# Expert rows weighted at their slots and added to x by gathering transfers, context added by a transfer, one shared group first

## The chip, the cores and the metric

The kernel runs on one core of a Trainium2 chip, in one launch. The metric is its time in microseconds (us), the median of the runs. Five engines work side by side, each through its own queue in order: TensorE (PE, with its weight loads as PEld), VectorE (DVE), ScalarE (ACT), GpSimd (POOL) and SyncE (SP), which issues most transfers. Where one engine needs another's result, it waits for a semaphore. Indirect and adding transfers are issued by GpSimd.

## What is computed

A decoder layer with three residual blocks on x of 16 x 128 tokens by 256 features, all in float32 with layer norms ahead of each block:

```python
x = x + moe(_layernorm(x))                 # routed experts and a shared expert
x = x + cross_attention(_layernorm(x), ctx_2048)
x = x + ffn(_layernorm(x))                 # 1-bit weights, 8-bit rows

# moe: two of E = 8 experts per token, C = 192 slots per expert
probs = jax.nn.softmax(xn @ W_gate, axis=-1)
topw, topi = jax.lax.top_k(probs, TOP_K)
xg = xpad[dispatch]                                   # rows gathered to slots
out = jax.vmap(_mlp)(xg, Wg, Wd, Ng, Nd)
wslot = wpad[dispatch, jnp.arange(E)[:, None]]
routed = jnp.zeros((T + 1, H), xf.dtype).at[dispatch.reshape(-1)].add((wslot[..., None] * out).reshape(-1, H))[:T]
return (routed + shared).reshape(B, S, H)

# cross attention, per batch of 128 tokens
p = jax.nn.softmax(scores, axis=-1)
h = (t_x - mu) * jax.lax.rsqrt(var + LN_EPS) * ln_gamma + ln_beta
h = jax.nn.relu(h)
w_t = jnp.einsum('ol,blt->bot', out_w, h) + out_b[None, :, None]
return w_t + input2                                   # input2 is the context
```

Each linear layer of moe and ffn rounds its rows to 8 bits by the largest absolute value of a row, and its weights to -1, 0, 1 by their mean absolute value. The down projections need the row's sum of squares and largest value first.

## The kernel before, in words

x lies in SBUF as `x_sb`, 16 tiles of 128 tokens by 256. The orders of all queues are written by hand.

*Routing.* VectorE finds the two experts and the slot of each token (`slot_f`), TensorE turns that into a table of tokens by slot (`slot_tok`), and GpSimd gathers the centred rows of 1536 slots from DRAM, 12 transfers of 128 rows (L499).

*Expert stage.* Seven groups of four tiles run through a software pipeline, `for n in range(NGR + 2)`, in which round n works on group n (here), prepares the rows of n + 1 (ahead), scales the hidden rows of n - 1 (back) and multiplies down n - 2 (last). `FIRST = SG // 2` is 2, so the groups are shared, shared, expert, expert, expert, shared, shared. On VectorE a round multiplies the gate into the hidden rows at L888, which is once per round. The expert weights are rounded by VectorE (`round_weights`, L736) and have a constant taken off by ScalarE (`less_magic`, L1164) in rounds 0 and 1, and are clipped a round later (L742). GpSimd takes one power -1/2 per round (L505). Expert rows are scaled (L924) and written to DRAM (`y_dram`, L444). Shared rows are added to x (L921).

*Attention stage.* Pairs of batches run through `for p in range(-1, NP + 2)`, NP = 8: ahead is p + 1, here p, back p - 1, last p - 2. For the pair ahead, GpSimd has gathered two rows of each token into `yg` (`gather`, L515, four transfers per pair, 32 in all, issued three rounds ahead and waited for with `y_here`), VectorE adds them with the token's weight (L1043, four per pair), takes the statistics (L1059 to L1065), GpSimd gives 1/sqrt (L597), and ScalarE normalises (L1315, `xln`). For the pair here TensorE forms theta, phi, g and the scores, VectorE the maximum (L1072), ScalarE the Exp (L1307), and GpSimd adds the context to x (L593). For the pair behind VectorE divides by the row sum (L1023), TensorE transposes (L1532) and multiplies (L1552, tx). For the last VectorE and GpSimd finish the norm (L1010 to L1014, L587, L1030), ScalarE takes relu, TensorE projects (L1562) and VectorE adds to x (L1101, xout). The feed-forward weights are summed, rounded and clipped in rounds 0 to 7, one per round.

*Feed-forward stage.* `ffn_step(n)` works on pair n with the same kind of pipeline. Up matmuls are L1444, the pair's row centring is L531 on GpSimd, down matmuls L1473. Steps -2 and -1 stand at the head of attention rounds 8 and 9, and step 0 follows after round 9.

## Time and profile before

| | us |
|---|---|
| runs | 332.1, 332.61, 338.09 |
| median | 332.61 |
| the profiled execution | 332.37 |
| its span, first to last instruction | 330.1 |

| engine | busy us | share of the span |
|---|---|---|
| TensorE | 203.4 | 62% |
| VectorE | 235.3 | 71% |
| ScalarE | 211.8 | 64% |
| GpSimd | 145.4 | 44% |

The profile is that of one execution. Times are counted from the span's start. "L1043" is line 1043 of the kernel. A row of the timeline has its start, its length in us, engine, line and operation, output and inputs, their shapes, how many instructions are merged in it, and in brackets how long the engine had been idle and what ended that.

### The profile page before, as it was taken

To read this page: it belongs to the slowest core of one execution; us is meant where nothing else is said; L and a number is where in the kernel's file an instruction comes from. 1 tells how busy PE (TensorE), PEld (TensorE's weight loads), DVE (VectorE), ACT (ScalarE), POOL (GpSimd) and SP (SyncE) were. 2 spreads that over 40 slices of the span, in tenths; PEclk is the share of its full clock that TensorE was granted. 3 is DMA by queue.
4 is the path that set the end of the run, shared out by engine and by line. 5 is a ranking of instruction groups with operands and counts; after the bars stand their busy time and mean duration, and the time that the engine had idled before them with its cause. 6 is when DMAs were issued, how large, how long until landed. Compare 5 with 4: busy or idle time off the path is not lost. (4 is left out here: it accounts for less than half of the span.)

```text
span 330.1 us, 4201 instructions
## 1 busy us (share of the span) xinstructions
PE 203.4 (62%) x1106; PEld 120.0 (36%) x1106; DVE 235.3 (71%) x659; ACT 211.8 (64%) x458; POOL 145.4 (44%) x263
## 2 busy tenths in 40 slices
PE   0950444355557425675994978853765877777953
PEld 0210433233434203443752654531221444443532
DVE  4569677989887645668889899654276888888442
ACT  1478769887888614486365557410254999799773
POOL 5640276001111176865574322035318677768330
PEclk9995555557776755599596767765575999799779
DMA  6999789700033132344642500000000010000011
GB/s 170 359 344 321 160 222 280 242 0 0 3 103 131 66 96 72 99 85 68 93 61 56 76 2 1 0 0 2 1 0 0 17 34 33 17 33 33 16 34 48
DMA packets 24776, 27.87 MB, mean 84 GB/s; under 512 B 3889, under 2 KB 21809, under 8 KB 24753
## 3 DMA queue, kind: packets, MB, share of 16 engines
q1 hardware_dynamic: 22640, 21.81, 22.3%
q0 software_dynamic: 2112, 5.79, 9.2%
q8 instruction: 9, 0.15, 0.2%
q14 instruction: 15, 0.11, 0.1%
HBM read 21.79 MB, written 5.80 MB: 84 GB/s over the span
## 5 line engine op out<-in xcount | busy, mean ns | idle before, releaser
L1444 PE MATMUL bank<-row_region,work_region 128*128 128x512 bf16 x128 | 37.5, 446 | 7.3 <-DVE work_region L953 5.1
L515 POOL DMA_INDIRECT raw_region<-expert_rows,tok_slot x32 | 31.4, 981 | 16.7 <-issue 8.2
L1354 PE MATMUL bank<-ident,work_region 128*128 128x128 f32 x56 | 15.2, 448 | 29.1 <-ACT work_region L1121 29.1
L1224 ACT ACTIVATE work_region<-bank,work_region 128x512 f32<-128x512 f32 x32 | 21.9, 687 | 14.2 <-PE bank L1444 8.9
L953 DVE TENSOR_TENSOR work_region<-bank,work_region 128x512 f32<-128x512 f32 x32 | 21.9, 690 | 11.8 <-ACT work_region L1224 10.9
L505 POOL TENSOR_TENSOR m<-m,minus_half 128x4 f32<-128x4 f32 x7 | 7.8, 1108 | 47.6 <-DVE m L905 47.5
L1444 PEld LDWEIGHTS bank<-row_region,work_region 128*128 128x128 bf16 x128 | 13.1, 110 | 27.6 <-issue 15.4
L1473 PE MATMUL bank<-row_region,work_region 128*128 128x256 bf16 x128 | 19.1, 299 | 5.8 <-DVE work_region L964 3.4
L499 POOL DMA_INDIRECT work_region<-centred_rows,slot_tok x12 | 13.0, 1080 | 21.7 <-DVE slot_tok L823 18.3
L1307 ACT ACTIVATE work_region<-bank,work_region 128x256 f32<-128x256 f32 x32 | 14.7, 472 | 11.0 <-DVE work_region L1072 11.0
L1354 PEld LDWEIGHTS bank<-ident,work_region 128*128 128x128 f32 x56 | 8.1, 204 | 34.8 <-ACT work_region L1121 34.8
L1286 ACT ACTIVATE work_region<-bank 128x512 f32<-128x512 f32 x16 | 9.3, 597 | 17.4 <-PE bank L1532 17.4
L1230 ACT ACTIVATE work_region<-work_region,magic 128x1024 f32<-128x1024 f32 x16 | 19.6, 1231 | 0.8 <-POOL work_region L567 0.8
L958 DVE TENSOR_REDUCE work_region<-work_region 128x1 f32<-128x1024 f32 x16 | 19.4, 1216 | 0.3
L531 POOL TENSOR_TENSOR work_region<-x_sb,work_region 128x512 f32<-128x512 f32 x8 | 8.3, 1040 | 22.3 <-issue 11.4
L1043 DVE SCALAR_TENSOR_TENSOR x_sb<-raw_region,tok_w,x_sb 128x256 f32<-128x256 f32 x32 | 13.3, 474 | 5.0 <-POOLq L523 4.2
L1121 ACT ACTIVATE work_region<-work_region,magic,m 128x256 f32<-128x256 f32 x28 | 14.6, 591 | 3.6 <-DVE m L711 3.6
L1235 ACT ACTIVATE work_region<-work_region 128x1024 bf16<-128x1024 f32 x16 | 16.7, 1045 | 0.0
L1473 PEld LDWEIGHTS bank<-row_region,work_region 128*128 128x128 bf16 x128 | 12.8, 106 | 10.5 <-DVE work_region L964 4.2
L1532 PE MATMUL bank<-ident,work_region 128*128 128x128 f32 x64 | 13.7, 385 | 4.2 <-DVE work_region L1023 4.2
L1562 PE MATMUL bank<-work_region,out_w 64*128 64x256 f32 x32 | 13.2, 498 | 4.8 <-ACT work_region L1291 4.3
L971 DVE SCALAR_TENSOR_TENSOR work_region<-bank,work_region,x_sb 128x256 f32<-128x256 f32 x16 | 7.7, 480 | 11.9 <-PE bank L1473 11.9
(253 smaller groups left out, 619.8 us busy)
## 6 DMA issues: line engine op xcount, KB each, us to landing
digit_region<-in_L_ffn_w_dram SPq DMA_DIRECT2D x3, 1024.0 KB, 12.9
centred_rows<-row_region SPq DMA_DIRECT2D x1, 2080.0 KB, 15.8
x_sb<-in_x_dram SPq DMA_DIRECT2D x4, 512.0 KB, 8.0
digit_region<-in_x_by_feature_dram SPq DMA_DIRECT2D x4, 512.0 KB, 8.6
raw_region<-in_L_attn_Wg_dram SPq DMA_DIRECT2D x1, 2048.0 KB, 13.3
work_region<-in_ctx_dram SPq DMA_DIRECT2D x8, 256.0 KB, 2.7
out_dram<-work_region SPq DMA_DIRECT2D x16, 128.0 KB, 1.7
expert_rows<-raw_region SPq DMA_DIRECT2D x3, 512.0 KB, 3.2
```

Of the source, the lines that this page charges most:

```text
L515: nc.gpsimd.indirect_dma_start(yg[:, k, j, :], None, y_dram, bass.IndirectOffsetOnAxis(ap=tok_slot[:, k, j:j + 1], axis=0)).then_inc(yg_in ...
L953: nc.vector.tensor_tensor(fh[:, j % 4, i * HALF:(i + 1) * HALF], bank[2 * i + 1][:, :], fsg[:, i, :], ALU.mult).then_inc(f_h, 1)
L958: nc.vector.tensor_reduce(fu[:, j // 2 % 2, 1, j % 2:j % 2 + 1], fh[:, j % 4, :], AX.X, ALU.max, apply_absolute_value=True).then_inc(f_ama ...
L1121: nc.scalar.activation(qm[:, n % 2, t, :], xn[:, n % 2, t, :], ACT.Identity, bias=magic[:, 0:1], scale=m1[:, n % 2, 4, t:t + 1]).then_inc( ...
L1224: nc.scalar.activation(fsg[:, i, :], bank[2 * i][:, :], ACT.Silu, scale=fx[:, n % 2, 7, q:q + 1]).then_inc(f_sg, 1)
L1230: nc.scalar.activation(fh[:, j % 4, :], fh[:, j % 4, :], ACT.Identity, bias=magic[:, 2:3], scale=fu[:, j // 2 % 2, 8, j % 2:j % 2 + 1]).th ...
L1235: nc.scalar.activation(fsq[:, j % 2, :], fh[:, j % 4, :], ACT.Square, accum_out=fu[:, j // 2 % 2, 0, j % 2:j % 2 + 1]).then_inc(f_sq, 1)
L1307: nc.scalar.activation(p_sb[:, here % 2, b, c, :], bank[2 + b][:, c * H:(c + 1) * H], ACT.Exp, bias=nmax[:, b, c:c + 1], accum_out=rsum[:, ...
L1354: ins = nc.tensor.transpose(bank[4 + t // 2][:, c:c + P], qm[:, n % 2, t, k * P:(k + 1) * P], ident[:, :])
L1444: ins = nc.tensor.matmul(bank[2 * i + u][:, :], fqT[:, n % 2, q, k, :], up_q[u][:, k, i * HALF:(i + 1) * HALF], start=(k == 0), stop=(k == ...
L1473: ins = nc.tensor.matmul(bank[7][:, j % 2 * H:(j % 2 + 1) * H], fhT[:, j % 2, k * P:(k + 1) * P], down_q[:, k, :], start=(k == 0), stop=(k ...
L1532: ins = nc.tensor.transpose(bank[4 + b][:, d * H + c * P:d * H + (c + 1) * P], p_sb[:, back % 2, b, c, d * P:(d + 1) * P], ident[:, :])
```

## The change

- The experts' scores of each token go to DRAM (`scores_by_token`). GpSimd gathers them back by slot (L536 of the changed kernel), VectorE picks the slot's own expert and multiplies the weight into the scale of the down projection. So expert rows in DRAM are weighted. A row of zeros is added for tokens without a slot.
- The gather of expert rows adds into `x_sb` itself (`compute_op=ALU.add`). A pair's second pass (k = 1) waits for its first. VectorE's L1043 goes.
- The context is added to `x_sb` by an adding transfer from DRAM, not by GpSimd's L593.
- `FIRST = 1`: shared, expert, expert, expert, shared, shared, shared. ScalarE rounds the gate and up weights of the experts ahead of the loop. In round 0 the next group's rows are prepared at its end. The first adding transfers stand ahead of the last two square roots of the loop.
- The division by the row sum moves from VectorE to ScalarE. The norm's product stays in its PSUM bank. The two halves of the output projection go to two banks.
- Feed-forward steps -2 and -1 stand at the end of attention rounds 6 and 7 (on TensorE and ScalarE step -1 after round 8), and step 0 between rounds 8 and 9.
- The transfers of feed-forward weights wait until the expert rows are gathered.

```diff
-        FIRST = SG // 2
+        FIRST = 1
...
+        def ffn_behind(p):
+            return {NP - 2: (-2,), NP - 1: (-1,), NP: (0,)}.get(p, ())
...
+            for g in range(XG):
+                sp.wait_ge(xg_in[g], 16 * G)
             for i, w in enumerate((w1T, w2T, w3T)):
...
+            def add_rows(p, k):
+                pool.wait_ge(e_out, G * (NGR - SG + p // 2 + 1) if p >= 2 * FIRST else G * (p // 2 + 1))
+                if k == 1:
+                    pool.wait_ge(y_added[p], 32)
+                for j in (2 * p, 2 * p + 1):
+                    nc.gpsimd.indirect_dma_start(
+                        x_sb[:, j, :], None, y_dram, bass.IndirectOffsetOnAxis(ap=tok_slot[:, k, j:j + 1], axis=0),
+                        compute_op=ALU.add).then_inc(y_added[p], 16)
+            for n in range(XG):
+                square_root(n)
+                for tile in range(n * G, n * G + G):
+                    nc.gpsimd.indirect_dma_start(
+                        slot_pr[:, tile, :], None, pr_dram,
+                        bass.IndirectOffsetOnAxis(ap=slot_tok[:, tile:tile + 1], axis=0)).then_inc(slot_pr_in[n], 16)
+            for n in range(XG, FIRST + XG + 2):
+                square_root(n)
...
+            add_rows(0, 0)
+            for n in range(FIRST + XG + 2, NGR):
+                square_root(n)
+            add_rows(0, 1)
+            add_rows(1, 0)
...
-                    pool.wait_ge(ctx_here[here % 2], 16 * (here // 2 + 1))
                     pool.wait_ge(a_xln, here + 1)
-                    xp = x_sb[:, 2 * here:2 * here + 2, :]
-                    nc.gpsimd.tensor_tensor(xp, xp, ctx_sb[:, here % 2], ALU.add).then_inc(a_res, 1)
+                    free(pool, a_res, 16 * here)
+                    nc.gpsimd.dma_start(x_sb[:, 2 * here:2 * here + 2, :],
+                                        ctx_in[2 * here:2 * here + 2].rearrange("b p h -> p b h"),
+                                        accum_op=ALU.add).then_inc(a_res, 16)
...
+                if p + 3 < NP:
+                    add_rows(p + 3, 0)
                 if p + 2 < NP:
-                    pool.wait_ge(yg_in[p + 2], 64)
-                    pool.sem_inc(y_here, 1)
-                if p + 3 < NP:
-                    gather(p + 3)
+                    add_rows(p + 2, 1)
+                for n in ffn_behind(p):
+                    ffn_step(n)
...
+                    if not shared:
+                        dve.wait_ge(slot_pr_in[g], 16 * G)
+                        link(nc.vector.tensor_tensor(slot_pr[:, tiles, :], slot_pr[:, tiles, :], slot_of[:, tiles, :],
+                                                     ALU.mult))
+                        link(nc.vector.tensor_reduce(slot_w[:, tiles], slot_pr[:, tiles, :], AX.X, ALU.add))
...
+                if n == 1:
+                    clip_weights(DOWN_JOB)
...
+                if ahead is not None:
+                    r = ahead % 2
+                    dve.wait_ge(y_added[ahead], 64)
...
+            act.wait_ge(winv_done, 2)
+            for e in range(E):
+                gate_up = flat(wg_f[:, e], "k n")
+                nc.scalar.activation(gate_up, gate_up, ACT.Identity, bias=magic[:, 0:1],
+                                     scale=winv[:, C_WG + e:C_WG + e + 1]).then_inc(wr_done, 1)
...
+                if back is not None:
+                    act.wait_ge(a_rinv, back + 1)
+                    for b in range(2):
+                        for c in range(KH):
+                            pbc = p_sb[:, back % 2, b, c, :]
+                            ins = nc.scalar.activation(pbc, pbc, ACT.Identity, scale=rinv[:, back % 2, c, b:b + 1])
+                        ins.then_inc(a_pn, 1)
...
+                    free(pe, a_h2, back)
...
+                if p == NP:
+                    pe.wait_ge(a_pTsb, 2 * NP)
+                    pe.wait_ge(a_tvar, NP - 1)
+                    ffn_step(-1)
+                    ffn_step(0)
```

On ScalarE, where the expert stage begins, from the evacuation of group 0's transposed rows on (`bank`), before the change:

```order
L1129 ACTIVATE work_region<-bank,magic 128x512 [waits e_tps] x2
L1183 ACT_TABLE_LOAD [waits e_f1]
L1183 ACTIVATE work_region<-bank,m 128x128 [waits e_up]
L1183 ACTIVATE work_region<-bank,m 128x128 x3
L1121 ACTIVATE work_region<-work_region,magic,m 128x256 [waits e_f1]
L1121 ACTIVATE work_region<-work_region,magic,m 128x256 x3
L1198 ACTIVATE work_region,m<-work_region 128x128 [waits e_h]
L1198 ACTIVATE work_region,m<-work_region 128x128 x3
L1129 ACTIVATE work_region<-bank,magic 128x512 [waits e_tps] x2
L1164 ACTIVATE wg_q<-raw_region,magic 128x1024 [waits wm_done] x4
```

and in the changed kernel (L1129, L1183, L1121, L1198 and L1164 are L1149, L1211, L1141, L1226 and L1180 there):

```order
L1149 ACTIVATE work_region<-bank,magic 128x512 [waits e_tps] x2
L1196 ACT_TABLE_LOAD
L1196 ACTIVATE tst_act<-magic 128x1
L1200 ACTIVATE raw_region<-raw_region,magic,winv 128x512 [waits winv_done]
L1200 ACTIVATE raw_region<-raw_region,magic,winv 128x512 x7
L1211 ACTIVATE work_region<-bank,m 128x128 [waits e_f1,e_up]
L1211 ACTIVATE work_region<-bank,m 128x128 x3
L1226 ACTIVATE work_region,m<-work_region 128x128 [waits e_h]
L1226 ACTIVATE work_region,m<-work_region 128x128 x3
L1180 ACTIVATE wg_q<-raw_region,magic 128x1024 [waits wr_done] x4
L1141 ACTIVATE work_region<-work_region,magic,m 128x256 [waits e_f1]
```

The eight roundings (L1200) stand ahead of the gate of round 0 (L1211), and the next rows (L1141) have moved from ahead of the squares to behind the four passes that take the constant off.

On GpSimd, one round of the attention stage before, from the last pair's rstd on (`m` and `work_region` hold small columns, `raw_region` the gathered rows):

```order
L587 TENSOR_TENSOR work_region<-work_region,minus_half 128x1 [waits a_tvar]
L593 TENSOR_TENSOR x_sb<-x_sb,work_region 128x512 [waits a_xln,ctx_even]
L597 TENSOR_TENSOR work_region<-work_region,minus_half 128x2 [waits a_var]
L515 DMA raw_region<-expert_rows,tok_slot 128x256 [waits yg_in4]
L515 DMA raw_region<-expert_rows,tok_slot 128x256 x3
```

and in the changed kernel:

```order
L611 TENSOR_TENSOR work_region<-work_region,minus_half 128x1 [waits a_tvar]
L616 DMA x_sb<-in_ctx_dram 128x2x256 [waits a_res,a_xln]
L622 TENSOR_TENSOR work_region<-work_region,minus_half 128x2 [waits a_var]
L528 DMA x_sb<-expert_rows,tok_slot 128x256 [waits e_out]
L528 DMA x_sb<-expert_rows,tok_slot 128x256
L528 DMA x_sb<-expert_rows,tok_slot 128x256 [waits y_added4,e_out]
L528 DMA x_sb<-expert_rows,tok_slot 128x256
```

The addition is now a transfer, and of the four gathers two are of the pair after next and two, the second pass, of the next pair ahead, each straight into x.

On TensorE, at the end of the attention stage, before (L1552 is tx, L1562 the output projection, L1465 the transposes of step -1, L1444 the up matmuls):

```order
L1552 MATMUL bank<-work_region 64x256 [waits a_h1,a_pTsb,a_gsb]
L1552 MATMUL bank<-work_region 64x256 x3
L1562 MATMUL bank<-work_region,out_w 128x256 [waits a_xout,a_relu]
L1562 MATMUL bank<-work_region,out_w 128x256 [waits a_wo]
L1568 MATMUL bank<-work_region 128x2 [waits a_st]
L1465 MATMUL bank<-ident_half,work_region 128x128 [waits f_qm]
L1465 MATMUL bank<-ident_half,work_region 128x128 x3
L1562 MATMUL bank<-work_region,out_w 128x256 [waits a_xout,a_relu]
L1562 MATMUL bank<-work_region,out_w 128x256 [waits a_wo]
L1444 MATMUL bank<-row_region,work_region 128x512 [waits f_qT]
L1444 MATMUL bank<-row_region,work_region 128x512 x7
L1444 MATMUL bank<-row_region,work_region 128x512 [waits f_h,f_qT]
```

and in the changed kernel, where these are L1596, L1604, L1508 and L1485:

```order
L1596 MATMUL bank<-work_region 64x256 [waits a_h2,a_pTsb,a_gsb]
L1596 MATMUL bank<-work_region 64x256 x3
L1604 MATMUL bank<-work_region,out_w 128x256 [waits a_xout,a_relu]
L1604 MATMUL bank<-work_region,out_w 128x256
L1613 MATMUL bank<-work_region 128x2 [waits a_xout,a_st]
L1508 MATMUL bank<-ident_half,work_region 128x128 [waits f_qm,a_tvar,a_pTsb]
L1508 MATMUL bank<-ident_half,work_region 128x128 x3
L1485 MATMUL bank<-row_region,work_region 128x512 [waits f_qT]
L1485 MATMUL bank<-row_region,work_region 128x512 x7
...
L1604 MATMUL bank<-work_region,out_w 128x256 [waits a_xout,a_relu]
L1604 MATMUL bank<-work_region,out_w 128x256
L1485 MATMUL bank<-row_region,work_region 128x512 [waits f_h,f_qT]
```

Step 0's up matmuls and the next transposes have moved ahead of pair 7's projection, which now stands between step 0 and step 1. The first tx waits for a_h2, where it waited for a_h1.

## Rows read from the trace of the kernel before

**Rows 1.** Windows: stretch, its length, busy us (instructions) of five engines, clock, DMA, GB/s.
```profile
45.20:117.30 72.10, 36.15 (x220) 23.43 (x220) 59.53 (x179) 59.97 (x163) 17.57 (x17) 0.62 0.37 110
117.30:204.20 86.90, 61.36 (x304) 38.53 (x304) 67.40 (x198) 47.43 (x112) 46.84 (x51) 0.70 0.35 66
204.20:235.60 31.40, 18.89 (x73) 11.45 (x74) 15.60 (x49) 6.87 (x18) 9.82 (x19) 0.61 0.00 1
```

**Rows 2.** Timeline of ScalarE, weights and rows ahead of the expert stage.
```profile
31.85 0.81 ACT L1155 ACTIVATE swg_f<-swg_f,magic,winv 128x512 f32<-128x512 f32 x1
...
32.57 0.58 ACT L1155 ACTIVATE swd_f<-swd_f,magic,winv 128x256 f32<-128x256 f32 x1
...
43.05 0.69 ACT L1129 ACTIVATE work_region<-bank,magic 128x512 bf16<-128x512 f32 x1 [0.21 <-PE bank L1354]
...
45.33 1.28 ACT L1183 ACT_TABLE_LOAD   x1 [1.60 <-DVE m L725]
```

**Rows 3.** Timeline of the expert stage: rounds 0, 3, 4 and 6, down weights.
```profile
48.71 0.68 DVE L888 TENSOR_TENSOR work_region<-bank,work_region 128x512 f32<-128x512 f32 x1
...
62.80 2.18 DVE L736 TENSOR_SCALAR raw_region<-raw_region,winv 128x256 f32<-128x256 f32 x8
...
65.01 2.00 ACT L1164 ACTIVATE wd_q<-raw_region,magic 128x2048 bf16<-128x2048 f32 x1
...
81.24 0.69 DVE L888 TENSOR_TENSOR work_region<-bank,work_region 128x512 f32<-128x512 f32 x1
...
90.38 0.69 DVE L888 TENSOR_TENSOR work_region<-bank,work_region 128x512 f32<-128x512 f32 x1
...
106.47 0.69 DVE L888 TENSOR_TENSOR work_region<-bank,work_region 128x512 f32<-128x512 f32 x1 [1.06 <-ACT work_region L1183]
```

**Rows 4.** Timeline, first gathers: first and fourth issue, first addition, first statistics.
```profile
115.23 1.04 POOL L515 DMA_INDIRECT raw_region<-expert_rows,tok_slot  x1 [4.54 <-DMA expert_rows<-raw_region]
...
119.07 0.95 POOL L515 DMA_INDIRECT raw_region<-expert_rows,tok_slot  x1 [0.30 <-issue]
...
122.05 0.48 DVE L1043 SCALAR_TENSOR_TENSOR x_sb<-raw_region,tok_w,x_sb 128x256 f32<-128x256 f32 x1 [4.21 <-POOLq L523]
...
123.64 0.42 DVE L1059 BATCH_NORM_STATS2 work_region<-x_sb 128x6 f32<-128x256 f32 x1
```

**Rows 5.** Groups of instructions: busy us, mean ns, idle before them and releasers.
```profile
L1043 DVE SCALAR_TENSOR_TENSOR x_sb<-raw_region,tok_w,x_sb 128x256 f32<-128x256 f32 x32 | 13.3, 474 | 5.0 <-POOLq L523 4.2 <-POOLq L600 0.8
...
L1023 DVE TENSOR_SCALAR work_region<-work_region 128x256 f32<-128x256 f32 x32 | 11.4, 418 | 0.0
```

**Rows 6.** Timeline of the attention stage: xln of pairs 1, 3, 4, 7.
```profile
134.85 1.09 ACT L1315 ACTIVATE work_region<-x_sb,work_region 128x256 f32<-128x256 f32 x2
...
156.36 1.09 ACT L1315 ACTIVATE work_region<-x_sb,work_region 128x256 f32<-128x256 f32 x2
...
163.75 0.41 DVE L1059 BATCH_NORM_STATS2 work_region<-x_sb 128x6 f32<-128x256 f32 x1
...
165.94 1.02 POOL L515 DMA_INDIRECT raw_region<-expert_rows,tok_slot  x1 [0.18 <-issue]
...
167.58 1.09 ACT L1315 ACTIVATE work_region<-x_sb,work_region 128x256 f32<-128x256 f32 x2
...
203.04 1.09 ACT L1315 ACTIVATE work_region<-x_sb,work_region 128x256 f32<-128x256 f32 x2
```

**Rows 7.** Timeline: last Exp, pair 7's projection, first up matmuls, L531 of pair 2, third pair's up.
```profile
213.06 0.21 ACT L1307 ACTIVATION_READ_ACCUMULATOR work_region<-bank,work_region 128x1 f32 x1
...
233.13 2.49 PE L1562 MATMUL bank<-work_region,out_w 64*128 64x256 f32 x4 [3.75 <-ACT work_region L1291]
...
235.55 3.60 PE L1444 MATMUL bank<-row_region,work_region 128*128 128x512 bf16 x8
...
247.73 1.04 POOL L531 TENSOR_TENSOR work_region<-x_sb,work_region 128x512 f32<-128x512 f32 x1 [7.45 <-issue]
...
258.45 0.39 PE L1444 MATMUL bank<-row_region,work_region 128*128 128x512 bf16 x1 [0.24 <-ACT work_region L1247]
```

More of the change, by code:

```diff
@@ L209, in decoder_layer @@
         raw_region.at = 0
-        yg = raw_region.take([P, 2, NT, H])
         tst_act = sb("tst_act", [P, 2])
@@ L1191, in _ @@
                                              scale=m2[:, b, 10, t:t + 1]).then_inc(e_hm, 1)
-                if ahead is not None:
+                if ahead is not None and n != 0:
                     whole_rows(ahead)
```

231 lines of the change are left out of this document (115 added, 116 removed).

## The prediction

> **What bounds the kernel now.** I read the windows by stage first, then each stage's timeline, then the chain of waits. The kernel has four stretches [rows 1]. In the expert stage (45.2 to 117.3 us) VectorE is busy 59.53 of 72.10 us and ScalarE 59.97: one round over four tiles passes from engine to engine, and VectorE, whose queue is in order, sets its pace, 9.14 us from one L888 to the next (81.24 to 90.38) [rows 3]. In the attention stage (117.3 to 204.2) VectorE is busy 67.40 of 86.90 us. The xln of a pair (L1315) is its mark: it starts at 134.85, 156.36, 167.58 and 203.04 for pairs 1, 3, 4 and 7, so six rounds take 68.2 us, 11.4 each [rows 6]. Two kinds of round are mixed there. Where TensorE is granted its lower level (1.2 GHz) the scores come last: 11.2 us (156.36 to 167.58). Where it has the upper one (2.4 GHz), scores are early and VectorE's queue comes last, with L1043 (4 x 474 ns) and L1023 (4 x 418 ns) in it [rows 5]. The attention's drain (204.2 to 235.6) has every engine half idle: TensorE 18.89 of 31.40 us, granted clock 0.61 [rows 1].
>
> **Stage one: one shared group first.** The sum follows L888, once per round. Round 0: ScalarE has its rows transposed at 43.74 [rows 2]. Now it loads the Silu table (1.28, earlier than before but no shorter), 0.2 for the one-column activation, and then rounds eight 512-column slices before it does the gate. Two L1155 start 0.72 apart, the first of them of this shape [rows 2], so 8 x 0.72 = 5.8. The gate starts at 51.0 and L888 at 52.1, instead of 48.71: +3.4. VectorE, relieved of its eight roundings, is idle in that time, as the rows of the next group have moved behind.
>
> Round 0 to 1: L888 and its two successors 2.1, rounding of the down weights 2.2 [rows 3], two small operations 0.4, then the next group's rows, which used to lie under ScalarE's gate, 3.6: 60.4. Then ScalarE's whole rows, transposes and evacuation (3.5), TensorE's up matmuls (2.1) and the gate (1.1): L888 of round 1 at 66.9. Round 2: ScalarE does gate, hidden rows, whole rows, squares and evacuation, then the 2.00 us of the down weights [rows 3], which end at 75.0. VectorE waits there for them, as the clip (0.7) now stands at the end of round 1 and not a round later: about 2.8 us lost. With the 4.2 us up to L888 and three small new operations for the slot weights (0.6), L888 is at 80.5. Then 9.7 + 9.7 (with slot weights), 9.1 and 7.0 (a last round without rows ahead): the seventh L888 at 116.0, instead of 106.47 [rows 3]: +9.5. So one shared round, which used to run while the expert weights were made ready, is now added behind.
>
> What it buys: the experts' rows are in DRAM before the loop ends. Before, the first gather starts at 115.23, its pair is there at 122.05 and the first statistics start at 123.64 [rows 4]. Now the first adding transfer starts near 118, the second pass must wait for it, and pair 0 is complete near 128.5, as the loop itself ends near 128.0. First statistics at 128.4: **+4.8**.
>
> **Stage two: transfers that add.** Off VectorE: 32 L1043 (4 x 0.42 = 1.7 a round) and 32 L1023 (1.1 to 2.2 a round); onto ScalarE: 32 scalings, 4 x 0.49 = 2.0 a round; off GpSimd: eight L593 (1.3 each), and in their place eight issues of a transfer of 256 KB. A pair's second pass is now issued at the end of the round before the one that wants it. Before, VectorE had a whole round more. So there is a loop through GpSimd: statistics of a pair, rstd, four issues, landing, statistics of the next. From statistics to the first issue 2.2 us (163.75 to 165.94) [rows 6]; three issue steps of 1.25 (119.07 is the fourth start after 115.23, 3.8 behind); from the fourth issue's start to the landing 3.0 (119.07 to 122.05) [rows 4]. Sum 8.95 + x, where x is what adding costs more than copying. The trace shows no adding transfer. Below: x = 0, a read of the destination hides. No gain is possible, since it does all that a copy does. Above: landing twice in a row, +3.0, and issue time doubled, 4 x 0.95 = 3.8, together 6.8. I take x = 1.0, near the copy's rows: data and count of rows are the same.
>
> The Trainium skill, DMA: Bandwidth & Descriptors, section Anatomy of one DMA, puts a GpSimd transfer at 2.0 us and its bytes at 436 GB/s. That is 2.3 us for 128 KB and 2.6 if it counts twice, an x of 0.3; by that the whole sum would come out some 3 us lower.
>
> Rounds at the lower clock keep their 11.2: xln to phi, g, transposes, scores, max, Exp, xln is unchanged, and the scalings lie beside TensorE's g. Rounds at the upper clock fall from VectorE's 11.4 to 12.1 to the larger of the transfer loop (9.95) and ScalarE, which then has 9.3 us of work in a round with a weight job. Mean of 9.95 and 11.2: 10.6; six rounds 63.6 instead of 68.2: **-4.6**.
>
> Entry: with statistics at 128.4, the first issue is at 130.6, the fourth at 134.3, landing at 138.3 with x = 1. VectorE must have it before the maximum of pair 0. Before, its second statistics were at 130.66, so the delay grows from +4.8 to +7.7: **+2.9**.
>
> The pair's transfers are serial. The Trainium skill, DMA: Bandwidth & Descriptors, section Rules for kernel authors, says that nothing holds the bytes between an adding transfer's read and its write, so that the earlier one's semaphore has to be waited for. It speaks against this change: the kernel has that wait, and no row of before shows what it costs.
>
> **Stage three: the feed-forward's first step ahead of the last attention round.** Let E be the end of the last Exp (213.27 [rows 7]). Before, the up matmuls start at E + 22.3 (235.55), after pair 7's output projection (233.13 to 235.5, four passes 2.49) [rows 7]. Now GpSimd scales rows of pair 0 before it makes pair 6's rstd, so h of pair 6 is 3 us later, and the tx matmuls of pair 7 wait for h, as it lies in their bank. Output of 6, xout, statistics: up starts at E + 15.9. But then pair 7's chain stands in every queue between step 0 and step 1. Statistics of pair 2, at 12.0 us after the start of up (GpSimd's L531 at 247.73 starts right behind) [rows 7], hold GpSimd 2.1 us more, then rstd 0.6, h 0.5, relu 0.5, projection 2.0 (between 1.45 at the upper level and 2.49). The next up starts 17.8 after the first, E + 33.7, instead of E + 33.1. Of 6.5 gained nothing is left; step 1 is then 1.2 shorter, as its absmax no longer waits for L531. Up to L1444 at 258.45: **-0.6**. The seventh round adds 0.5, as ScalarE's scalings precede its evacuations: **+0.5**. After that nothing changes.
>
> **Costed at nothing**: the scores to DRAM and 12 gathers of 32-byte rows (GpSimd is idle 47.5 us between the L505; they would cost if one landed over 9 us after its square root); feed-forward weights later (landing by 75, wanted at 129); scores by both halves, h in PSUM, loads of context.
>
> **Sum.** 330.1 + 4.8 + 2.9 - 4.6 + 0.5 - 0.6 = 333.1 us of span. The profiled execution took 332.37, 2.3 beyond its span, and is 0.24 below the median 332.61. 333.1 + 2.3 + 0.2 = 335.6. A measurement of this kernel can tell about 2% from no change, so 326.0 and 339.3 are the limits.
>
> **Rivals.**
> A, the relief pays in full: TensorE keeps its upper level in all rounds, x = 0. Rounds are ScalarE's 9.3, six of them 55.8: -12.4; entry +1.9 and seventh round -2; the first step's chain shrinks with the faster matmuls, -5. 330.1 + 4.8 + 1.9 - 12.4 - 2 - 5 = 317.4 of span, 319.9 with the 2.5 around it. For it: VectorE loses 3 us a round. Against it: granted clock 0.70 [rows 1], and TensorE still idles through Exp and xln.
> B, the adding transfer is the new bound. It decides once the loop passes 11.2, so x above 2.3. At x = 4, midway in its bounds, 13.0 a round: +9.8 in place of -4.6, entry +5.9: 330.1 + 4.8 + 5.9 + 9.8 + 0.5 - 0.6 = 350.5 of span, 353.0. For it: reads and writes the destination, two passes serial. Against: rows of the copy.
> C, the expert stage costs nothing: ScalarE's slices overlap better, or the seventh round fits the gaps. Then 335.6 - 4.8 = 330.8. Against it: VectorE is busy 59.53 of 72.10 us and gets an idle stretch of 7.
> D, the feed-forward's head keeps its gain (pair 7's chain is shorter than I count): 335.6 - 6 = 329.6.
>
> **Chances.** Forecast 0.45, A 0.12, B 0.18, C 0.12, D 0.13. The range reaches from 324 (between A and D) to 347 (B at x near 3.5). Over 2% faster 0.18: A and a part of D with C. Over 2% slower 0.26: B and the forecast with x of 2. Within 2%: 0.56. The forecast's own range is 329 to 341.
>
> **What would show it.** First gate of round 0 near 51.0, seventh L888's counterpart near 116, first statistics near 128.4. Issue-to-landing of the adding gathers 4.0 (x = 1), issue 0.95 each. xln of pair 1 to pair 7: 63.6. Up matmuls 16 after the last Exp, the next 18 later. I am wrong if VectorE never waits for an adding transfer in the attention rounds, if one takes over 6 us to land, or if the drain's gain stays.

## The result, and the profile after

The changed kernel takes 347.69 us (median of 4, 347.04 to 348.44), the kernel before 335.35 in the same comparison. The ratio is 1.050, 95% interval 1.043 to 1.056: slower. Ratios here leave out the executions in the slower of the chip's two states, so this one is not the quotient of the two medians (1.037). The forecast was 335.6 in a range of 324 to 347.

The page of the changed kernel: span, engines, granted clock of TensorE.

```profile
span 346.7 us, 4194 instructions
...
PE 208.1 (60%) x1099; PEld 122.9 (35%) x1106; DVE 207.1 (60%) x602; ACT 229.7 (66%) x499; POOL 179.8 (52%) x275
...
PEclk9995555566666655665558555865665998889868
```

Windows of the changed kernel: expert stage; xln of pair 1 to pair 7; on to the first up matmuls; on to the end (columns as in [rows 1]).

```profile
45.20:128.70 83.50, 38.89 (x224) 25.00 (x224) 58.73 (x183) 64.24 (x170) 36.26 (x33) 0.60 0.37 101
144.50:220.40 75.90, 59.95 (x274) 37.56 (x274) 37.70 (x126) 49.61 (x122) 50.40 (x38) 0.59 0.48 73
220.40:246.60 26.20, 14.70 (x70) 9.40 (x70) 13.12 (x41) 11.00 (x29) 9.90 (x21) 0.67 0.06 10
246.60:346.70 100.10, 67.92 (x409) 36.78 (x414) 64.93 (x109) 70.69 (x97) 52.22 (x152) 0.83 0.07 22
```

Its timeline (start, length): the seventh L922 (before: L888), first statistics (L1058), xln (L1353) of pairs 1 and 7, first up matmuls (L1485), and those of step 1.

```profile
114.72 0.69 DVE L922 TENSOR_TENSOR work_region<-bank,work_region 128x512 f32<-128x512 f32 x1 [1.49 <-ACT work_region L1211]
...
128.66 0.75 DVE L1058 BATCH_NORM_STATS2 work_region<-x_sb 128x6 f32<-128x256 f32 x2 [1.24 <-DMA x_sb<-expert_rows,tok_slot]
...
144.54 1.09 ACT L1353 ACTIVATE work_region<-x_sb,work_region 128x256 f32<-128x256 f32 x2
...
220.44 1.10 ACT L1353 ACTIVATE work_region<-x_sb,work_region 128x256 f32<-128x256 f32 x2
...
246.64 2.54 PE L1485 MATMUL bank<-row_region,work_region 128*128 128x512 bf16 x7 [1.01 <-ACT work_region L1280]
...
262.67 6.18 PE L1485 MATMUL bank<-row_region,work_region 128*128 128x512 bf16 x16
```

Set against [rows 4], [rows 6] and [rows 7], these marks split the 16.6 us of span:

| stretch | before | after | change | forecast |
|---|---|---|---|---|
| to the first statistics | 123.6 | 128.7 | +5.0 | +4.8 |
| on to xln of pair 1 | 11.2 | 15.9 | +4.7 | +2.9 |
| six rounds, xln 1 to 7 | 68.2 | 75.9 | +7.7 | -4.6 |
| xln 7 to the first up matmuls | 32.5 | 26.2 | -6.3 | -5.9 |
| first up matmuls to the end | 94.5 | 100.1 | +5.5 | +5.8 |

The forecast's +0.5 for the seventh round, which follows xln 7, stands in the fourth row. So nearly all that was missed lies in the attention rounds. There the groups of instructions and the DMA issues (last figure: median us to landing, counted from the start of the issue) show a new wait:

```profile
L528 POOL DMA_INDIRECT x_sb<-expert_rows,tok_slot x32 | 51.7, 1615 | 14.5 <-issue 7.3 <-DMA expert_rows<-raw_region 4.2 <-DVE x_sb L962 2.7
...
L1058 DVE BATCH_NORM_STATS2 work_region<-x_sb 128x6 f32<-128x256 f32 x16 | 6.0, 418 | 43.0 <-DMA x_sb<-expert_rows,tok_slot 43.0
...
x_sb<-expert_rows,tok_slot POOLq DMA_INDIRECT x32, 4.5
```

VectorE stands 43.0 us in front of statistics. One turn of the loop is in the timeline:

```profile
152.38 0.75 DVE L1058 BATCH_NORM_STATS2 work_region<-x_sb 128x6 f32<-128x256 f32 x2 [7.51 <-DMA x_sb<-expert_rows,tok_slot]
...
153.72 0.72 POOL L622 TENSOR_TENSOR work_region<-work_region,minus_half 128x2 f32<-128x2 f32 x1 [2.39 <-DVE work_region L1064]
154.63 1.66 POOL L528 DMA_INDIRECT x_sb<-expert_rows,tok_slot  x1 [0.19 <-issue]
...
160.30 1.54 POOL L528 DMA_INDIRECT x_sb<-expert_rows,tok_slot  x1 [0.30 <-issue]
...
164.80 0.75 DVE L1058 BATCH_NORM_STATS2 work_region<-x_sb 128x6 f32<-128x256 f32 x2 [7.11 <-DMA x_sb<-expert_rows,tok_slot]
```

2.25 us to the first issue, 5.67 to the fourth, 4.50 to the landing: 12.42. All turns but the last take 11.9 to 13.3. What VectorE lost in work it stands waiting: busy 37.70 of 75.90 us. TensorE's granted clock from xln 1 to xln 7 is 0.59, in the kernel before 0.75 (1.0 is 2.4 GHz, 0.5 is 1.2 GHz). That this makes the rounds longer is not shown: in e12_after, the changed kernel again, it is 0.67 and the rounds are as long.

```profile
143.70:219.90 76.20, 57.55 (x270) 37.08 (x270) 36.97 (x125) 49.78 (x122) 50.41 (x38) 0.67 0.48 73
```

### The profile page after: what moved, and what is told of

It is laid out like the page before. It is cut to its first block and busy times, and to the rows that moved or that the text cites. A ratio compares the mean times of both kernels' runs of the same rounds, so it can differ in the third digit from the quotient of the medians.

```text
span 346.7 us, 4194 instructions
## 1 busy us (share of the span) xinstructions
PE 208.1 (60%) x1099; PEld 122.9 (35%) x1106; DVE 207.1 (60%) x602; ACT 229.7 (66%) x499; POOL 179.8 (52%) x275
## 5 line engine op out<-in xcount | busy, mean ns | idle before, releaser
L528 POOL DMA_INDIRECT x_sb<-expert_rows,tok_slot x32 | 51.7, 1615 | 14.5 <-issue 7.3
L1485 PE MATMUL bank<-row_region,work_region 128*128 128x512 bf16 x121 | 37.2, 459 | 5.6 <-DVE work_region L991 2.9
L1395 PE MATMUL bank<-ident,work_region 128*128 128x128 f32 x56 | 15.2, 448 | 39.4 <-ACT work_region L1141 39.4
L1257 ACT ACTIVATE work_region<-bank,work_region 128x512 f32<-128x512 f32 x32 | 21.9, 687 | 16.5 <-PE bank L1485 11.2
L1058 DVE BATCH_NORM_STATS2 work_region<-x_sb 128x6 f32<-128x256 f32 x16 | 6.0, 418 | 43.0 <-DMA x_sb<-expert_rows,tok_slot 43.0
L519 POOL TENSOR_TENSOR m<-m,minus_half 128x4 f32<-128x4 f32 x7 | 8.7, 1237 | 34.0 <-DVE m L939 34.0
L513 POOL DMA_INDIRECT work_region<-centred_rows,slot_tok x12 | 11.7, 978 | 21.8 <-DVE slot_tok L850 18.4
L1485 PEld LDWEIGHTS bank<-row_region,work_region 128*128 128x128 bf16 x128 | 13.2, 113 | 26.0 <-issue 14.7
L1345 ACT ACTIVATE work_region<-bank,work_region 128x256 f32<-128x256 f32 x32 | 14.7, 470 | 10.4 <-DVE work_region L1089 10.4
L1596 PE MATMUL bank<-work_region 128*64 128x256 f32 x64 | 13.6, 567 | 11.3 <-DVE work_region L1071 11.3
L622 POOL TENSOR_TENSOR work_region<-work_region,minus_half 128x2 f32<-128x2 f32 x8 | 8.5, 1056 | 16.2 <-DVE work_region L1064 16.2
L1141 ACT ACTIVATE work_region<-work_region,magic,m 128x256 f32<-128x256 f32 x28 | 14.5, 591 | 3.3 <-DVE m L737 3.3
L1575 PE MATMUL bank<-ident,work_region 128*128 128x128 f32 x64 | 14.5, 403 | 3.7 <-ACT work_region L1310 3.7
## 6 DMA issues: line engine op xcount, KB each, us to landing
out_dram<-work_region SPq DMA_DIRECT2D x16, 128.0 KB, 1.7
```

The lines of the kernel that those rows point to most:

```text
L528: nc.gpsimd.indirect_dma_start(x_sb[:, j, :], None, y_dram, bass.IndirectOffsetOnAxis(ap=tok_slot[:, k, j:j + 1], axis=0), compute_op=ALU. ...
L1141: nc.scalar.activation(qm[:, n % 2, t, :], xn[:, n % 2, t, :], ACT.Identity, bias=magic[:, 0:1], scale=m1[:, n % 2, 4, t:t + 1]).then_inc( ...
L1257: nc.scalar.activation(fsg[:, i, :], bank[2 * i][:, :], ACT.Silu, scale=fx[:, n % 2, 7, q:q + 1]).then_inc(f_sg, 1)
L1345: nc.scalar.activation(p_sb[:, here % 2, b, c, :], bank[2 + b][:, c * H:(c + 1) * H], ACT.Exp, bias=nmax[:, b, c:c + 1], accum_out=rsum[:, ...
L1395: ins = nc.tensor.transpose(bank[4 + t // 2][:, c:c + P], qm[:, n % 2, t, k * P:(k + 1) * P], ident[:, :])
L1485: ins = nc.tensor.matmul(bank[2 * i + u][:, :], fqT[:, n % 2, q, k, :], up_q[u][:, k, i * HALF:(i + 1) * HALF], start=(k == 0), stop=(k == ...
```

## Experiments

All marks in one table (us, one profiled execution each; ratio to the kernel before with its interval). T1, T2 and T3 are the theories that the expectations of e1_copy and e3_ctx name.

| kernel | ratio | first stat. | six rounds | xln 7 to up | up to end |
|---|---|---|---|---|---|
| before | 1 | 123.6 | 68.2 | 32.5 | 94.5 |
| changed | 1.050 (1.043-1.056) | 128.7 | 75.9 | 26.2 | 100.1 |
| changed again, e12_after | 1.049 (1.044-1.054) | 128.0 | 76.2 | 25.6 | 103.1 |
| e1_copy | 1.015 (1.005-1.026) | 125.5 | 70.5 | 25.9 | 99.0 |
| e2_swap | 1.024 (1.015-1.033) | 128.6 | 69.1 | 26.0 | 99.1 |
| e3_ctx | 1.045 (1.032-1.057) | 128.9 | 74.5 | 26.0 | 99.6 |
| e4_stage1 | 1.058 (1.047-1.069) | 130.4 | 75.7 | 26.3 | 99.6 |
| e5_ffn | 1.029 (1.019-1.039) | 128.3 | 76.7 | 26.6 | 91.9 |
| e6_far | 1.012 (1.004-1.020) | 128.9 | 64.5 | 25.6 | 99.6 |
| e8_far_ctx | 1.007 (1.003-1.011) | 128.5 | 61.6 | 25.8 | 99.7 |
| e9_far_ctx_ffn | 0.9995 (0.994-1.005) | 127.8 | 62.2 | 27.5 | 95.3 |
| e7_div | 0.979 (0.971-0.987) | 123.8 | 65.8 | 28.7 | 95.8 |
| e7 again, e11_div_again | 0.974 (0.966-0.982) | 122.1 | 67.4 | 28.7 | 91.5 |
| e10_copy_add | 0.973 (0.968-0.978) | 126.5 | 61.0 | 29.3 | 91.4 |
| e15_copy_add_head | 0.980 (0.966-0.993) | 125.2 | 61.0 | 26.5 | 100.3 |
| e13_late | 1.045 (1.031-1.059) | 127.9 | 75.5 | 25.8 | 101.3 |
| e14_copy_late | 1.009 (1.003-1.014) | 125.7 | 68.7 | 25.6 | 100.1 |
| e16_no_root | 1.039 (1.024-1.053) | 128.0 | 76.8 | 23.8 | 101.1 |
| e17_copy_no_root | 1.006 (1.001-1.010) | 125.8 | 69.9 | 23.7 | 102.1 |

### Is it the adding, or the loop?

e1_copy takes the addition out of the row transfers:

```diff
-                        x_sb[:, j, :], None, y_dram, bass.IndirectOffsetOnAxis(ap=tok_slot[:, k, j:j + 1], axis=0),
-                        compute_op=ALU.add).then_inc(y_added[p], 16)
+                        x_sb[:, j, :], None, y_dram,
+                        bass.IndirectOffsetOnAxis(ap=tok_slot[:, k, j:j + 1], axis=0)).then_inc(y_added[p], 16)
```

> The changed kernel with its 32 row gathers copying instead of adding (the expert rows then overwrite x, so the expert layer's sum is left out; queue, order, waits and bytes are the same). Theory T1, the loop through GpSimd with adding transfers sets the attention rounds: the loop from one pair's statistics to the next (12.4 us in the changed kernel: 2.25 to the first issue, 5.7 for three issue steps, 4.5 to the landing) falls to about 9 (3 x 1.25 and 3.0 to the landing); the wait of VectorE's statistics for the transfers falls from 43 us to under 15, rounds fall to about 10.6, and the time from 347.7 to about 334. Rival T2, the adding itself is cheap and the rounds are long from something else (the scalings on ScalarE, the context transfer, TensorE's clock): time stays within 3 us of 347.7.

336.75 us. Its group of gathers and two of its statistics:

```profile
L528 POOL DMA_INDIRECT x_sb<-expert_rows,tok_slot x32 | 32.6, 1019 | 14.0 <-issue 7.9 <-DMA expert_rows<-raw_region 4.2 <-DVE x_sb L962 1.8
...
143.43 0.75 DVE L1058 BATCH_NORM_STATS2 work_region<-x_sb 128x6 f32<-128x256 f32 x2 [4.74 <-DMA x_sb<-expert_rows,tok_slot]
...
155.65 0.75 DVE L1058 BATCH_NORM_STATS2 work_region<-x_sb 128x6 f32<-128x256 f32 x2 [5.93 <-DMA x_sb<-expert_rows,tok_slot]
```

T2 falls: 11 us hang on the addition. In the traces, where the spans differ by 13.0 us, 6.2 of them lie ahead of xln 1 and 5.4 in the six rounds. T1 holds for an issue (1019 ns instead of 1615) and for the first two turns (134.35 to 143.43 is 9.08; the forecast's loop at x = 0 was 8.95). But from the third turn on the last transfer lands not 2.9 but 5.65 to 6.0 us after its issue, the loop is 12, and VectorE still waits 32.3 us. So even a copy in that place would have set the pace.

What grows is seen in the landings of one turn (us from issue: least, median, most). First the first turn of e1_copy, then its third, then the third of the changed kernel, whose rows stand above:

```profile
DMA to landing us min/median/max: 2.7/2.7/2.8
...
DMA to landing us min/median/max: 3.7/4.5/6.0
...
DMA to landing us min/median/max: 4.5/4.5/4.9
```

In the order of issue the four copies of the middle row take 3.7, 4.2, 4.9 and 6.0: they are issued 1.3 us apart and land 1.9 to 2.4 apart, one queued behind the other. From the first issue to the last landing it is 10.0 us with copies and 10.2 with additions, where the first turns have 6.6 and 9.5. So adding costs 3 us in a turn at first, and from the third on little, as the copies wait for each other there. More on this below.

e2_swap changes one thing in GpSimd's queue:

```diff
-                if p + 3 < NP:
-                    add_rows(p + 3, 0)
                 if p + 2 < NP:
                     add_rows(p + 2, 1)
+                if p + 3 < NP:
+                    add_rows(p + 3, 0)
```

> The changed kernel with one order swapped in GpSimd's queue: in each round the second pass of pair p+2 is issued ahead of the first pass of pair p+3. T1: the loop loses two of its four issues (3.7 us) and no more waits for a first pass; 12.4 becomes 2.25 + 1.9 + 4.5 = 8.7 us, below the rounds' own 11.2; six rounds fall from 75.9 to about 64, time about 336. T2 (the price of adding lies in contention or the rounds are bound elsewhere): under 3 us gained, 345 or more.

340.0 us: 7.7 gained of 12 expected. VectorE's wait falls only to 36.1 us. The statistics' own loop is shorter by two issues, and a second loop has come up on GpSimd, where the second pass waits for the first, issued last a round earlier. Timeline of e2_swap: the last first-pass issue and the next second pass.

```profile
149.68 1.55 POOL L528 DMA_INDIRECT x_sb<-expert_rows,tok_slot  x1 [0.30 <-issue]
...
154.90 1.66 POOL L528 DMA_INDIRECT x_sb<-expert_rows,tok_slot  x1 [1.61 <-DMA x_sb<-expert_rows,tok_slot]
```

5.2 us of landing and 5.7 of issue are a loop of 10.9. e6_far issues the first pass a round earlier still:

```diff
-                if p + 3 < NP:
-                    add_rows(p + 3, 0)
+                if p == -1:
+                    add_rows(2, 0)
                 if p + 2 < NP:
                     add_rows(p + 2, 1)
+                if p + 4 < NP:
+                    add_rows(p + 4, 0)
```

> As e2_swap, but the first pass is issued one round earlier still: in round p GpSimd issues pair p+2's second pass, then pair p+4's first. In e2_swap the second pass stood waiting 1.1 to 2.6 us a round for the first pass to land (a loop of 5.7 us of issue and 5.2 to the landing, 10.9). T1: with that wait gone only GpSimd's own work is left, about 10 us a round (four issues 7.4, context 1.0 to 1.9, two roots 1.2), and rounds fall to about 10.5: time 335 to 338, at best 3 us below e2_swap. If the landing itself (transfers competing for the 16 engines) is what binds, the time stays at 340.

336.7 us, six rounds 64.5. With the same 32 adding transfers, put where no loop goes through four issues and a landing, the rounds lose 11.4 us: that is T1's size. The transfers still hold up VectorE, which waits 31.0 us in this group of e6_far, 20 of them in the six rounds:

```profile
L1060 DVE BATCH_NORM_STATS2 work_region<-x_sb 128x6 f32<-128x256 f32 x16 | 6.0, 418 | 31.0 <-DMA x_sb<-expert_rows,tok_slot 31.0
```

e3_ctx and e8_far_ctx add the context by GpSimd's tensor operation again (`nc.gpsimd.tensor_tensor(xp, xp, ctx_sb[:, here % 2], ALU.add)`), in the changed kernel and in e6_far.

> The changed kernel with the context added by GpSimd's tensor operation, as before the change (1.3 us a pair), instead of by an adding transfer of 256 KB (1.9 us to issue). T1: both stand behind the four issues and inside the landing wait, so the loop is the same and the time stays at 347.7 within 2 us. T3, the context transfer stands in the queue of the row transfers and lengthens their landing (4.5 us instead of the 3.9 of the first rounds): the landing falls to 3.9, rounds by 0.6 to 1, time to about 342.

> e6_far and the context added by GpSimd's tensor operation as before the change. T1 with GpSimd's own work as the rest of the bound: the tensor operation (1.3 us) in place of the issue (1.9, of which 1.0 before the next instruction starts) changes a round by under 0.5 us, the time within 3 us of e6_far. If the context transfer lengthens the row transfers' landing, 4 us or more below e6_far.

346.35 and 334.25 us. Within the bounds of T1: 1 to 3 us. In e3_ctx the landing does not return to 3.9 (4.3 to 4.8 from the third turn on), so T3 falls. VectorE's wait in this group of e8_far_ctx is 20.4 us:

```profile
L1060 DVE BATCH_NORM_STATS2 work_region<-x_sb 128x6 f32<-128x256 f32 x16 | 6.0, 417 | 20.4 <-DMA x_sb<-expert_rows,tok_slot 20.4
```

### The expert stage

e4_stage1 puts it back (`FIRST = SG // 2`, roundings of the gate and up weights on VectorE, no early table load).

> The changed kernel with the expert stage put back: two shared groups first, expert weights rounded on VectorE in rounds 0 and 1, no early Silu table load. If the new order of the expert stage costs the 5.0 us by which the first statistics moved (123.64 to 128.66), the seventh round's end comes back from 114.7 to about 107, but the expert rows then reach DRAM later than in the changed kernel, so the first adding transfer starts near 114 to 116 and the first statistics fall near 125: time about 344. If the new order pays for itself (expert rows ready earlier), the time is 347.7 or above.

350.8 us, slower than the changed kernel. VectorE is through earlier, and then waits 10.27 us. Timeline of e4_stage1:

```profile
117.98 1.66 DVE L951 SCALAR_TENSOR_TENSOR x_sb<-bank,m,x_sb 128x256 f32<-128x256 f32 x4 [1.95 <-PE bank L1438]
...
117.22 1.65 POOL L524 DMA_INDIRECT x_sb<-expert_rows,tok_slot  x1 [4.25 <-DMA expert_rows<-raw_region]
...
130.41 0.75 DVE L1047 BATCH_NORM_STATS2 work_region<-x_sb 128x6 f32<-128x256 f32 x2 [10.27 <-DMA x_sb<-expert_rows,tok_slot]
```

The new order costs VectorE 7 us (its last L962 begins at 125.25, this one at 117.98), but two serial passes want the rows early. The first statistics come 130.4 - 123.6 = 6.8 us later than before with the old order and 5.0 with the new.

### The feed-forward's first step

e5_ffn puts the steps back behind the attention's last rounds in all four queues (`if p >= NP: ffn_step(p - NP - 2)`, as before).

> The changed kernel with the feed-forward's first step put back behind the attention's last rounds, in all four queues. The forecast's step: the early start gains 6.5 us at its head and gives all but 0.6 back to pair 7's chain between steps 0 and 1, so putting it back costs under 2 us: 348 to 350. Rival D: the head keeps its gain and is worth about 6 us, so the time rises to about 353.

343.0 us: it got faster, below both expectations. Its first up matmuls and those of step 1:

```profile
247.31 3.20 PE L1484 MATMUL bank<-row_region,work_region 128*128 128x512 bf16 x8
...
256.41 3.24 PE L1484 MATMUL bank<-row_region,work_region 128*128 128x512 bf16 x8 [2.17 <-ACT work_region L1280]
```

Step 1 follows 9.1 us after step 0; in the changed kernel it is 16.0 (246.64 to 262.67), as pair 7's chain stands between them. And the head start is 0.4 us (1.7 and 2.8 in the two pairs below), not 6: without the early step the drain is 26.6 us from xln 7 to the first up matmuls, against 32.5 before. So most of the 6.3 us comes from the other edits. e7_div, below, shows the larger part of it.

e9_far_ctx_ffn and e15_copy_add_head ask the same where no pass is late.

> e8_far_ctx with the feed-forward's first step behind the attention's last rounds, as in e5_ffn: the changed kernel's weighting at the slots and adding transfers kept, the three costs found so far taken out. If the costs are independent, the 7.5 us of span that e5_ffn took off come off here too: 334.25 becomes about 327, ratio to before 0.98 to 0.985. If the early first step only cost time because the transfers were late, it stays at 334.

> e10_copy_add (0.973) with the feed-forward's first step ahead of the last attention round as in the changed kernel. The traces so far: from the first up matmuls to the end 99.0 to 103.1 us with the early step, 91.4 to 95.8 without; from the last xln to the first up matmuls 1 to 3 us less with it. So it should cost 3 to 6 us here: 0.983 to 0.991. The forecast's step: nothing, 0.973.

e9_far_ctx_ffn has 0.9995 against e8's 1.007: 332.5 us, where 327 was expected if the costs were independent. e15_copy_add_head has 0.980 with the step, against e10's 0.973 without it. The intervals of both pairs overlap. In the traces the two kinds stay apart: from up to the end 99.0 to 103.1 us in every kernel with the early step, 91.4 to 95.8 in every one without. Part of that is TensorE's clock: e7_div and e11_div_again are one kernel and have 95.8 at a granted clock of 0.82 and 91.5 at 0.91. At one granted clock, 0.86, it is 99.7 in e8_far_ctx and 95.3 in e9_far_ctx_ffn, which differ in this step alone; with the 1.7 us of head start that is 2.7 net. By the ratios the early step costs 2 to 3 us in two of the pairs and 7 in the changed kernel.

### What taking work off VectorE is worth

e7_div and e11_div_again are the kernel before with the 32 divisions on ScalarE, as the diff ahead has them, and nothing else.

> The kernel before with one part of the change alone: the 32 divisions of the scores moved from VectorE to ScalarE, copying gathers a round ahead as before. The forecast's reading: VectorE's queue ends last in the rounds at the upper clock, so taking 1.7 us a round off it gains there and nothing at the lower clock: rounds 11.4 to about 11.0, 2 to 4 us faster than before, 0.990 in ratio. Rival: VectorE is the attention's bound in all rounds, 8 us faster, 0.975. Other rival: ScalarE's scalings now precede th and ph of the next pair and the transposes wait for them, 1.005 or more.

> e7_div again, the kernel before with the division on ScalarE alone, in more rounds and beside the two others on one chip: 0.98, interval within 0.01.

0.979 and 0.974, faster than before, the second less surely: its six times lie from 323.2 to 334.1 us, with a median of 328.4 against 332.6. Windows of e7_div, as those of the changed kernel above:

```profile
136.30:202.10 65.80, 53.41 (x270) 34.02 (x270) 50.50 (x145) 49.36 (x122) 33.18 (x36) 0.77 0.37 61
202.10:230.80 28.70, 16.94 (x79) 9.55 (x79) 14.74 (x42) 11.04 (x30) 9.54 (x19) 0.68 0.00 1
230.80:326.60 95.80, 68.41 (x413) 37.58 (x412) 63.52 (x104) 70.32 (x96) 52.42 (x153) 0.82 0.07 23
```

1 to 2 us come from the six rounds, and 3.8 from the drain (28.7 instead of 32.5). There VectorE's last maximum starts 5.0 us after xln 7, and before it was 7.6, with 2.15 us of division standing ahead of it. Two rows of the kernel before, then one of e7_div:

```profile
205.07 2.15 DVE L1023 TENSOR_SCALAR work_region<-work_region 128x256 f32<-128x256 f32 x4
...
210.61 1.29 DVE L1072 TENSOR_REDUCE work_region<-bank 128x2 f32<-128x512 f32 x2 [2.67 <-PE bank L1543]
...
207.09 1.29 DVE L1064 TENSOR_REDUCE work_region<-bank 128x2 f32<-128x512 f32 x2 [0.77 <-PE bank L1542]
```

e10_copy_add keeps of the change what needs no adding transfer of rows: weighting at the slots, division on ScalarE, h in PSUM, context by an adding transfer, output by halves. The rows are copied a round ahead into the old buffer, and VectorE adds them:

```diff
-                    dve.wait_ge(y_added[ahead], 64)
...
+                if ahead is not None:
+                    dve.wait_ge(y_added[ahead], 64)
+                    for k in range(2):
+                        if k == 1:
+                            await_(added)
+                        for j in (2 * ahead, 2 * ahead + 1):
+                            added = mark(nc.vector.tensor_tensor(x_sb[:, j, :], x_sb[:, j, :], yg[:, k, j, :],
+                                                                 ALU.add))
+                    await_(added)
```

> The changed kernel with the adding transfers of expert rows replaced by copying gathers a round ahead and 32 unweighted additions on VectorE, and the expert stage and the feed-forward's first step as before. Kept: weighting at the slots, division on ScalarE, h in PSUM, context by an adding transfer, output by halves. If VectorE's additions are no bound once the division is gone, it lies at or below e7_div: ratio 0.97 to 0.98, and the drain (last xln to the first up matmul) falls from e7_div's 28.7 us to the changed kernel's 26. If the kept parts cost, 0.985 or more.

323.44 us, 0.973 (0.968 to 0.978): faster than both kernels, and with e7_div's interval overlapping its own. Windows and additions of e10_copy_add:

```profile
137.60:198.60 61.00, 44.87 (x270) 29.38 (x270) 45.94 (x149) 49.05 (x123) 35.72 (x36) 0.83 0.59 91
198.60:227.80 29.20, 16.60 (x77) 9.84 (x76) 14.20 (x45) 11.16 (x29) 9.44 (x19) 0.63 0.07 10
227.80:319.20 91.40, 63.40 (x414) 34.69 (x412) 63.66 (x105) 70.47 (x96) 52.45 (x153) 0.91 0.07 24
```

```profile
L1055 DVE TENSOR_TENSOR x_sb<-x_sb,raw_region 128x256 f32<-128x256 f32 x32 | 12.1, 419 | 5.3 <-DMA raw_region<-expert_rows,tok_slot 5.0
```

The 12.1 us of additions are back on VectorE and the six rounds are the shortest of all, 61.0 against 61.6 in e8_far_ctx, which has them in transfers. So rounds this short need no relief of VectorE from the additions. What the relief would bring with no wait for transfers beside it, no run shows, nor which of the kept parts takes 5 us off the rounds of e7_div. The expected drain of 26 did not come (29.3).

### Why the landing grows

Three suspects of the growth from the third turn on were taken away in turn. The context load of SP's queue, which began beside the gathers, was moved behind the statistics (`sp.wait_ge(a_var, p + 1)`, the loop written out), so that it lands ahead of the turn's last issue:

> The changed kernel with the loads of the context (SP's queue, pairs 2 to 7) started a few microseconds later, when the statistics of that pair are through, so that they no longer run beside the gathers (the loop of these loads is written out for it). If the context load lengthens the landing, the last issue to the statistics falls from 4.5 to 4.9 us to 3.9 in all rounds, and the six rounds from 75.9 to about 71. If GpSimd's root beside the last issue does it, the landing stays at 4.5 to 4.9 and the time at 347 to 348.

> e1_copy (copying gathers, so the expert layer's sum is left out) with the context loads later as in e13_late. If these loads lengthened the landing, it falls from 5.7 to 6.0 us to 2.9 in all rounds, the loop from 12.0 to about 9.0, below what the rounds need otherwise, and the time from 336.75 to about 330. If not, 336 to 337.

Then GpSimd's one-column root L611, which starts within 1 us of the last issue only from pair 3 on:

> The changed kernel with the root of the mixed norm (GpSimd's L611, one column, once a round) left out: VectorE copies the variance in its place, so this norm is not divided rightly. If the root beside the last issue lengthens the landing, it is 3.9 us in all rounds instead of 4.5 to 4.9, and the time 343 to 345. If something else does it, landing and time stay (347 to 348).

> e1_copy with the same root left out (and the expert layer's sum too, as there). If the root lengthens the landing, it is 2.9 us in all rounds instead of 5.7 to 6.0, the loop 9.0 instead of 12.0 and the time about 328 to 331; if not, 336 to 337.

None does it alone. From the third turn to the last but one the landing stays at 4.5 to 4.8 us (e13), 5.3 to 5.4 (e14), 4.4 to 5.6 (e16) and 5.5 to 5.8 (e17); in e3_ctx, without the context's adding transfer, it is 4.3 to 4.8. No run takes away two of them at once. The move of the load gives perhaps 0.4 us a turn with copies. Without the root the first up matmuls follow xln 7 after 23.7 to 23.8 us instead of 26, and e17_copy_no_root lies 3 us under its expectation. Where it belongs stood in the trace of the kernel before. These are landings of its copying gathers (us from issue: least, median, most), of those issued from 114 to 121, from 142 to 154, and from 154 to 165 us:

```profile
DMA to landing us min/median/max: 2.7/2.8/3.6
...
DMA to landing us min/median/max: 3.6/4.3/4.6
...
DMA to landing us min/median/max: 3.9/4.4/4.8
```

The growth is there without any addition, by 1.5 us, and was invisible in the rounds as nobody waited. In the turn from 165.94 us the four take 3.7, 3.8, 4.6 and 4.9: there too the later ones land later. What causes it stays open.

## Why the prediction was wrong, point by point

**Stage one: right within 2 us.** Forecast L922 at 52.1, 66.9, 80.5 and 116.0; measured 51.8, 65.7, 78.7 and 114.7. First adding transfer 115.99 (118), first statistics 128.66 (128.4), +5.0 for +4.8. Rival C is out. e4 adds that the 4.8 is not the price of the new order: the old one has 6.8.

**Stage two: this step failed, in the term "8.95 + x".** The loop was seen, its size was not. It is 11.9 to 13.3 us, not 9.95, so it and not the forecast's mean of 10.6 sets the rounds:
- "Three issue steps of 1.25": an adding issue takes 1.56 us and the next follows 1.86 after it, so 5.67 instead of 3.75, +1.9.
- "From the fourth issue's start to the landing 3.0": this was read from the very first gathers. Its median is 4.4 in the same trace 40 us later, +1.4. No step of the forecast looked at those rows.
- These two are not independent. With copies, which are issued faster, the last of four lands later still: 5.65 to 6.0 us after its issue in e1_copy from the third turn on.

Measured against 8.95, x was 2.9 to 4.4, inside the bounds given (0 to 6.8), and I put it at 1.0 "near the copy's rows". But x was to be what adding costs more than copying, and e1_copy parts the two. In the first two turns copies take 8.8 and 9.1 us, as the forecast said, and additions 3 more: there x was too small. From the third turn on copies take 11.8 to 12.4 and additions 0.2 to 0.9 more: there the 8.95 was too small by 3, and an x of 1.0 would have been right.

Rival B said that adding decides above 2.3; at x = 3.4 its rounds are 12.4, six of them 74.4 us (75.9 measured), and it gave 353 at x = 4. Its numbers are what happened, and it had 0.18. Its cause, the addition, holds for the first two turns; for the later ones its number came out by luck.

The Trainium skill, DMA: Bandwidth & Descriptors, section Anatomy of one DMA, led to 2.3 us for 128 KB. The last copy of the first turns lands 2.9 us after its issue starts (e1_copy), near it; the adding ones of later turns at 4.5 to 4.9 are twice that, and the measurement decides.

**Entry:** +4.7 for +2.9, by the same term.

**Relief of VectorE: not shown.** The six rounds were put at 63.6 us; e6_far has 64.5, e8_far_ctx 61.6. But VectorE still waits for transfers in both, 31.0 and 20.4 us, so the nearness of the numbers is partly luck. And e10_copy_add keeps VectorE's additions and has 61.0.

**Serial passes:** a second pass that follows its first by one round costs GpSimd 1.1 to 2.6 us in the first five rounds of e2_swap, and nothing two rounds behind it (e6_far). That wait is the one which the Trainium skill, DMA: Bandwidth & Descriptors, section Rules for kernel authors, asks for, and these are its prices. In the changed kernel it is 2.35 at the first pair, shared with a wait for VectorE, and hidden behind the other issues in the rounds.

**Stage three: right in its sum, wrong in its parts.** -0.8 for -0.1, with the seventh round in both. The up matmuls start 26.2 us after xln 7 for 26.6: the last Exp ends 1.3 later after it than before, for the forecast's 0.5, and they follow 14.7 after the Exp, for 15.9. Between the steps it is 16.0 for 17.8. But I gave the gain at the head to the early step and costed the other edits in the drain (division, h in PSUM, output by halves) at nothing. Without the early step the drain is 26.6, 27.5 and 29.3 us (e5, e9, e10) against 32.5, so they are worth 3 to 6 us by themselves, and the early step loses 2 to 7. Rival D is out: the head's gain does not stay. Two errors met there and hid each other.

**Rival A** is out for this kernel, and its premise (x = 0) would not have brought it about: e1_copy is at 336.75.

Of what was to show it wrong, "VectorE never waits for an adding transfer" and "over 6 us to land" did not happen. The test that would have caught it is the one I named without a limit: issue 0.95 and landing 4.0, which came out as 1.56 and 4.5.

## What to carry to other kernels

When an edit makes somebody wait for a transfer that was hidden, price the loop with the landings of the stretch where it will run, and with the most, not the least: nobody had waited, so the best row proves nothing. Count how many issues stand between the event that starts a turn and the transfer that is wanted; putting the urgent pass first and the other two rounds ahead was worth 11 us with the same transfers. Where transfers go out in a row, take the landing of the last of the row, since the median hides how they queue. And when an edit moves a head forward, ask for the same stretch without the move: a sum that fits can hide a gain and a loss from two different parts.

## What was not expected of the hardware

An adding gather of 128 rows of 1 KB holds GpSimd's queue for 1.56 us where a copying one takes 0.95 (1.86 us against 1.25 from one start to the next). A direct adding transfer of 256 KB took 1.27 to 1.91 us to issue and landed after 5.2. GpSimd's gathers land 2.8 us after their issue at 115 to 121 us and 4.2 to 4.4 from 142 us on, in a kernel with copies alone; neither a load on another queue nor a small root nor the context's transfer is by itself the reason. From then on four copies issued 1.3 us apart land about 2 us apart, and four additions issued 1.9 apart need no longer in all. The granted clock of one kernel's stretch differs between executions without its length following: 0.59 and 0.67 in the six rounds of the changed kernel, 75.9 and 76.2 us long.
